# Edge lists loaded behind x, sort keys turned by halves, and a histogram of 64 by 100 columns

**Profiler page.** How to read it: one execution, slowest core, us unless ns; L and a number is a source line. 1 busy time by engine, 2 the same in 40 slices (tenths; PEclk the granted TensorE clock), 3 DMA queues, 4 the chain that set the end, 5 groups by cost and what they waited for, 6 DMA issues and landing times. The chain is left out here.

```text
span 5463.0 us, 68121 instructions
## 1 busy us (share of the span) xinstructions
PE 3627.1 (66%) x15969; PEld 2685.5 (49%) x15971; DVE 3843.9 (70%) x5768; ACT 2039.5 (37%) x7877; POOL 2625.9 (48%) x2633
## 2 busy tenths in 40 slices
PE   4465167366666666666666666269995555997998
PEld 2233056244444444444444444157995555335887
DVE  6988589588888888888888888575235798503111
ACT  1111200355555555555555555043551100322332
POOL 0000358777777777777777776603662200001332
PEclk9777555688888888888888888589996577998999
DMA  3100301788888888888888887533225000401111
GB/s 102 41 35 29 123 28 46 225 242 240 241 242 241 241 242 241 240 242 240 241 242 240 241 242 226 173 106 112 70 70 164 20 0 8 156 0 32 47 52 33
DMA packets 366122, 785.96 MB, mean 144 GB/s; under 512 B 66084, under 2 KB 211538, under 8 KB 365519
## 3 DMA queue, kind: packets, MB, share of 16 engines
q0 software_dynamic: 187264, 597.05, 38.4%
q1 hardware_dynamic: 178774, 187.93, 10.2%
HBM read 639.63 MB, written 146.06 MB: 144 GB/s over the span
## 5 line engine op out<-in xcount | busy, mean ns | idle before, releaser
L1054 POOL DMA_INDIRECT at_kv<-kv_table,at_index x1920 | 1814.7, 945 | 592.1 <-issue 551.4
L1087 PE MATMUL at_sums<-at_weighted,ident 128*128 128x264 f32 x3840 | 1305.1, 498 | 832.4 <-DVE at_weighted L1195 832.3
L1087 PEld LDWEIGHTS at_sums<-at_weighted,ident 128*128 128x128 f32 x3840 | 875.3, 239 | 1232.9 <-DVE at_weighted L1195 1037.4
L1139 ACT ACTIVATE at_state<-at_state,at_fade 128x33 f32<-128x33 f32 x3840 | 870.5, 310 | 136.6 <-DVE at_state L1205 131.2
L1176 DVE TENSOR_TENSOR at_product<-at_kv,at_query 128x1024 f32<-128x1024 f32 x480 | 585.9, 1221 | 220.8 <-DMA at_kv<-kv_table,at_index 217.2
L1183 DVE TENSOR_REDUCE at_score<-at_product 128x32 f32<-128x1056 f32 x480 | 601.3, 1253 | 49.8 <-DVE at_product L1176 0.5
L1195 DVE TENSOR_TENSOR at_weighted<-at_kv,at_power 128x1056 f32<-128x1056 f32 x480 | 598.3, 1246 | 0.0
L1078 PE MATMUL at_query<-q_all,ident 128*128 x960 | 351.9, 455 | 88.5 <-PEq L907 76.5
L1130 ACT ACTIVATE at_power<-at_gap 128x32 f32<-128x32 f32 x480 | 96.5, 201 | 789.5 <-DVE at_gap L1189 789.5
L1765 POOL IOTA routed_slots_node<- 128x50 f32 x1 | 0.2, 173 | 666.2 <-ACTq L1762 666.2
L1078 PEld LDWEIGHTS at_query<-q_all,ident 128*128 128x128 f32 x960 | 234.9, 245 | 148.4 <-issue 89.4
(11 more groups left out here) (582 smaller groups left out, 6212.4 us busy)
## 6 DMA issues: line engine op xcount, KB each, us to landing
part_states<-at_state SPq DMA_DIRECT2D x480, 136.0 KB, 3.5
at_kv<-kv_table,at_index POOLq DMA_INDIRECT x1920, 3.9
kv_table<-qkv_kv SPq DMA_DIRECT2D x50, 260.0 KB, 2.1
xn<-mixture_y SPq DMA_DIRECT2D x12, 896.0 KB, 8.9
mixture_w<-in_L_ffn_W SPq DMA_DIRECT2D x16, 512.0 KB, 9.3
routed_wd<-in_L_ffn_Wd SPq DMA_DIRECT2D x8, 1024.0 KB, 11.9
extra_states<-at_empty SPq DMA_DIRECT2D x1, 6800.0 KB, 35.3
jr_more<-extra_states SPq DMA_DIRECT2D x7, 952.0 KB, 7.0
```

Of the source, the lines that this page charges most:

```text
L1054: nc.gpsimd.indirect_dma_start(kv[:, u, j, :], None, kv_dram, bass.IndirectOffsetOnAxis(ap=index[:, u, j:j + 1], axis=0)).then_inc(gathere ...
L1087: last = nc.tensor.matmul(to, ident[:], weighted[:, u % RING, j, :], start=(j == 0), stop=(j == QUAD - 1))
L1139: last = nc.scalar.activation(state[:, u % SLOTS, at], state[:, (u - 1) % SLOTS, at], ACT.Copy, scale=fade[:, u % RING, h:h + 1])
```

**Timings so far.**

- median of 3 runs: 5464.13 us
- profiled execution: 5465.09 us, span 5463.0 us
- busy share: PE, DVE, ACT, POOL: 66%, 70%, 37%, 48%
- layer norm statistics on DVE: 26.86 us; end of the reciprocal 45.98 us
- first exchange of the sort: 72.80 us
- first and last transpose of the keys (PE): 232.3 and 529.5 us
- histogram products: 752.7 to 922.4 us
- 752 to 923 us, busy: PE, DVE, POOL: 162.4, 163.6, 151.5 us; POOL finishes 65 instructions; PE clock 0.50
- a POOL gather in that window, and after it: 2.3 to 2.4 us, and 0.95 us (with 0.30 us to issue)
- elsewhere, 50 products of 125 x 128 by 150 columns: 5.94 us; (5.94 - 0.33) / 49 = 114 ns each
- attention loop starts: 998.64 us

**Task.**

```python
def _L0_gnn_ref(h, row, col, ...):        # row = src, col = dst
    s = jnp.einsum('ehd,ehd->eh', q[row], k[col])
    m = jax.ops.segment_max(s, row, num_segments=n)
    p = jnp.exp(s - m[row])
    ...
    out = jax.ops.segment_sum(attn[:, :, None] * v[col], row, num_segments=n)

def _L1_gnn_ref(x, ...):
    ...
    deg = jax.ops.segment_sum(jnp.ones_like(src, dtype=x.dtype), dst, num_segments=N)

x = x + _L0_gnn_ref(_layernorm(x, axis=-1), src, dst, ...)
```

**Modification.** Three things. (1) The two memsets and two transfers of the edge lists move from the sort into `load_x`, behind x in the same queue, without a wait there. (2) Around each turn of the keys, the multiplication or exchange is done by halves of 1024 columns, TensorE is told of each half, and the first exchange behind the first turn of a merge starts with the left half while ScalarE still copies the right one. (3) The histogram takes 6 low bits (64 columns) as the stationary operand and 100 high values as the moving one; two products with the identity and a shifted identity put the 64 x 100 table together as 128 x 50.

```diff
-def load_x(nc, st, name, x_dram, x):
+def load_x(nc, st, name, x_dram, x, raw, edges, edges_loaded):
...
             nc.vector.memset(x[:, FULL:NB, :], 0.0).then_inc(zeroed, 1)
+            nc.vector.memset(raw[0][:], PAD_ROW - 1).then_inc(padded, 1)
+            nc.vector.memset(raw[1][:], 0).then_inc(padded, 1)
...
             sp.dma_start(x[0:TAIL, FULL, :], x_dram[FULL * P:N, :]).then_inc(loaded, 16)
+            sp.wait_ge(padded, 2)
+            for to, of in zip(raw, edges):
+                sp.dma_start(to[0:RP, 0:RE], of.rearrange("(p e) -> p e", p=RP)).then_inc(edges_loaded, 16)
             sp.wait_ge(loaded, 32)
...
-                sp.wait_ge(padded, 2)
-                sp.dma_start(raw[0][0:RP, 0:RE], src.rearrange("(p e) -> p e", p=RP)).then_inc(loaded, 16)
-                sp.dma_start(raw[1][0:RP, 0:RE], dst.rearrange("(p e) -> p e", p=RP)).then_inc(loaded, 16)
                 projection.store(sp)
...
-                nc.vector.memset(raw[0][:], PAD_ROW - 1).then_inc(padded, 1)
-                nc.vector.memset(raw[1][:], 0).then_inc(padded, 1)
...
+                def exchange_after_turn(half):
+
+                    dve.wait_ge(copied, state["turns"])
+                    exchange_in(SIDES[0], half)
+                    dve.wait_ge(half_out, state["turns"])
+                    exchange_in(SIDES[1], half)
+                    state["at"] = 1 - state["at"]
+
+                def exchange_before_turn(half):
+
+                    dve.wait_ge(exchanged, state["done"])
+                    for side in SIDES:
+                        exchange_in(side, half)
+                    for n in (2, 0):
+                        dve.wait_ge(exchanged, state["done"] - n)
+                        dve.sem_inc(to_turn, 1)
+                    state["at"] = 1 - state["at"]
+
                 def turn_keys():
 
-                    dve.sem_inc(to_turn, 1)
                     state["turns"] += 1
                     dve.wait_ge(half_turned, 2 * state["turns"] - 1)
                     to = keys[1 - state["at"]]
-                    nc.vector.tensor_copy(to[:, 0:SL // 2], turned[:, 0:SL // 2]).then_inc(half_out, 1)
-                    dve.wait_ge(half_out, 2 * state["turns"])
+                    nc.vector.tensor_copy(to[:, SIDES[0]], turned[:, SIDES[0]]).then_inc(copied, 1)
...
-                    link(nc.vector.tensor_scalar(keys[1 - state["at"]][:], keys[state["at"]][:], change[:, n:n + 1], None, ALU.mult))
+                    for side in SIDES:
+                        nc.vector.tensor_scalar(keys[1 - state["at"]][:, side], keys[state["at"]][:, side], change[:, n:n + 1], None,
+                                                ALU.mult).then_inc(to_turn, 1)
...
                     for m in range(n - 1, -1, -1):
-                        exchange(1 << m)
-                    dve.wait_ge(exchanged, state["done"])
+                        if m == n - 1 and m:
+                            exchange_after_turn(1 << m)
+                        elif m:
+                            exchange(1 << m)
+                        else:
+                            exchange_before_turn(1)
                     turn_keys()
...
-                    pe.wait_ge(to_turn, n + 1)
                     for c in range(CHUNKS):
+                        if c % (CHUNKS // 2) == 0:
+                            pe.wait_ge(to_turn, 2 * n + 1 + c // (CHUNKS // 2))
...
-                            last = nc.tensor.matmul(table[:, 0:NB], low_hot[:, u, :, t], high_hot[:, u, :, t], start=False, stop=False)
+                            last = nc.tensor.matmul(table[:, 0:2 * NB], low_hot[:, u, :, t], high_hot[:, u, :, t], start=False, stop=False)
...
+                pe.wait_ge(counts_ready, 1)
+                nc.tensor.matmul(whole[:, 0:NB], ident[0:LOWS, :], counts[:, 0, :], start=True, stop=False)
+                nc.tensor.matmul(whole[:, 0:NB], shift[:], counts[:, 1, :], start=False, stop=True).then_inc(joined, 1)
...
-                    nc.vector.tensor_tensor(low_hot[:, u], numbers[:], col_low[:, at].unsqueeze(1).to_broadcast([P, P, TILES]),
+                    nc.vector.tensor_tensor(low_hot[:, u], numbers[:, 0:LOWS, :], col_low[:, at].unsqueeze(1).to_broadcast([P, LOWS, TILES]),
                                             ALU.is_equal).then_inc(hot_ready, 1)
-                    nc.vector.tensor_tensor(high_hot[:, u], numbers[:, 0:NB, :], col_high[:, at].unsqueeze(1).to_broadcast([P, NB, TILES]),
+                    nc.vector.tensor_tensor(high_hot[:, u], numbers[:], col_high[:, at].unsqueeze(1).to_broadcast([P, 2 * NB, TILES]),
                                             ALU.is_equal).then_inc(hot_ready, 1)
...
+                dve.wait_ge(counted, GROUPS + 1)
+                nc.vector.tensor_copy(counts[:], table[:, 0:2 * NB].rearrange("p (b two) -> p two b", two=2)).then_inc(counts_ready, 1)
```

More of the change, by code:

```diff
@@ L182, in _ @@
             nc.scalar.activation(tmp[:], rstd[:], ACT.Sqrt).then_inc(root_ready, 1)
-def load_x(nc, st, name, x_dram, x):
+def load_x(nc, st, name, x_dram, x, raw, edges, edges_loaded):
     zeroed = st.sem(f"{name}_zeroed")
     loaded = st.sem(f"{name}_loaded")
+    padded = st.sem(f"{name}_padded")
     with nc.Block() as block:
@@ L338, in after, with sort_edges @@
             self.act_step(engine, self.STEPS - 1, 0, more=0)
-def sort_edges(nc, st, src, dst, scratch, raw, ident, iota_part, projection):
+def sort_edges(nc, st, loaded, scratch, raw, ident, iota_part, projection):
     assert N <= 1 << 13
@@ L362, in sort_edges @@
         turned = ctx.enter_context(nc.psum_tensor("so_turned", [P, SL], F32))
-        padded = st.sem("so_padded")
-        loaded = st.sem("so_loaded")
         chain = st.sem("so_chain")
@@ L368, in sort_edges @@
         half_turned = st.sem("so_half_turned")
+        copied = st.sem("so_copied")
         half_out = st.sem("so_half_out")
@@ L408, in _, with exchange_in @@
                 state = {"at": 0, "done": 0, "turns": 0}
-                def exchange(half, mirrored=False):
-                    if state["done"]:
-                        dve.wait_ge(exchanged, state["done"])
-                    of, to = (k[:].rearrange("p (n two h) -> p n two h", two=2, h=half)
+                def exchange_in(columns, half, mirrored=False):
+                    of, to = (k[:, columns].rearrange("p (n two h) -> p n two h", two=2, h=half)
                               for k in (keys[state["at"]], keys[1 - state["at"]]))
@@ L420, in exchange @@
                     state["done"] += 2
+                def exchange(half, mirrored=False):
+                    if state["done"]:
+                        dve.wait_ge(exchanged, state["done"])
+                    exchange_in(slice(0, SL), half, mirrored)
+                    state["at"] = 1 - state["at"]
+                SIDES = (slice(0, SL // 2), slice(SL // 2, SL))
+                def exchange_after_turn(half):
[5 more added lines that the diff above has]
+                def exchange_before_turn(half):
+                    dve.wait_ge(exchanged, state["done"])
+                    for side in SIDES:
[3 more added lines that the diff above has]
+                        dve.sem_inc(to_turn, 1)
                     state["at"] = 1 - state["at"]
                 def turn_keys():
-                    dve.sem_inc(to_turn, 1)
                     state["turns"] += 1
@@ L443, in _ @@
                     dve.wait_ge(exchanged, state["done"])
-                    link(nc.vector.tensor_scalar(keys[1 - state["at"]][:], keys[state["at"]][:], change[:, n:n + 1], None, ALU.mult))
+                    for side in SIDES:
+                        nc.vector.tensor_scalar(keys[1 - state["at"]][:, side], keys[state["at"]][:, side], change[:, n:n + 1], None,
+                                                ALU.mult).then_inc(to_turn, 1)
                     state["at"] = 1 - state["at"]
                     turn_keys()
+                    if n == 1:
+                        dve.wait_ge(copied, state["turns"])
+                        dve.wait_ge(half_out, state["turns"])
                     for m in range(n - 1, -1, -1):
-                        exchange(1 << m)
-                    dve.wait_ge(exchanged, state["done"])
+                        if m == n - 1 and m:
[4 more added lines that the diff above has]
+                            exchange_before_turn(1)
                     turn_keys()
+                    dve.wait_ge(copied, state["turns"])
+                    dve.wait_ge(half_out, state["turns"])
                     half = SL // 2
@@ L873, in __init__, with edge_lists @@
         self.line_dram = dram("part_quad_line", (2, 512), I32)
-def edge_lists(nc, st, parts, cols_dram, q_dram, q_all, ends_at, masks, iota_free, iota_part, degree):
+def edge_lists(nc, st, parts, cols_dram, q_dram, q_all, ends_at, masks, iota_free, iota_part, ident, degree):
+    LOWS = P // 2
     with ExitStack() as ctx:
@@ L887, in edge_lists @@
```

(38 more changed lines are left out.)

**Forecast.** Savings in three stages ahead of the attention loop were carried to the end unchanged, with VectorE alone pacing the histogram and GpSimd's gathers ending that stage. Rounded, 18 + 14 + 15 = 47 us gave 5417 us, range 5407 to 5436.

**Outcome.** The kernel now needs 0.55% more time.

The changed kernel takes 5495.84 us (5493.12 to 5496.87, 4 runs) against 5464.02 us (5462.52 to 5464.27) for the kernel before: ratio 1.0055, 95% interval 1.0043 to 1.0067. It is 32 us slower, where 47 us faster was forecast. The profiled execution took 5493.12 us, its span is 5491.0 us.

A forecast was written before the change was run, and what follows sets the result against it.

The forecast's parts named there:

- The edge loads: Start of the sort: edge lists loaded behind x arrive during the layer norm statistics, so the sort starts about 18 us earlier.
- The turns by halves: Sort, 14 turns of the keys: halves fill waits for TensorE and ScalarE, split exchanges pay 0.3 us each; net gain about 14 us.
- VectorE's part of the histogram: Histogram one-hots: at 0.52 ns an element, 4264 elements take about 2.53 us a group, against 1892 + 829 ns for 4628.
- The join: End of the histogram: the added join of the table lies within VectorE's slack.
- what held a product of TensorE: Histogram products: the 128-column weight load holds the 100 ns; 64 columns with 100 moving take about 83 ns, saving 18 us.
- The 83 ns: Histogram: expected time of a product with 64 stationary and 100 moving columns, leaving VectorE alone to set the pace.
- The worst case named in the prediction: Edge transfers delay x, 100 moving columns raise a product to 114 ns, split exchanges outweigh waits: 5480 us; slower given 0.01.
- GpSimd's chain: Gathers ending the histogram stage, 44.57 us after VectorE: one gather gets through per group, so the chain moves up with the histogram.

**Why the prediction was wrong.**

**Main cause.** The change swapped a 128 by 50 product for a 64 by 100 one. The moving operand of that product is read with a step of 52 bytes, and the time of a product followed the number of such columns: 100 ns for 50, 177 ns for 100. 62 groups of 26 products then took 286 us instead of 170. With the histogram of before put back and the rest of the change kept, the kernel took 5439.31 us beside 5474.35 for the kernel before; with the whole change it takes 5495.84 beside 5464.02. With both operands read contiguously and nothing else of it changed but the counted values and a clamp of the degree, it took 5407.2 us beside 5468.67. A slower kernel had been given a chance of 0.01.

**The edge loads: right.** About 18 us was forecast from loading the edges behind x. The first exchange of the sort moved from 72.80 to 54.69 us, 18.1 us. x came 0.5 us later (the layer norm statistics start at 27.35 instead of 26.86 us).

**The turns by halves: right, 14 us forecast, 16.2 measured** from the first to the last transpose of the keys. VectorE's wait for TensorE fell by 13.5 us over 14 turns and the one for ScalarE by 6.6, and the split exchanges and multiplications cost about 4.8 us: a half-width min takes 690 ns against 1225, as the 692 ns of another 512-column instruction had said.

**VectorE's part of the histogram: right.** 2.53 us a group was forecast, 1025 + 1506 ns measured. The 0.52 ns an element behind it is the slope between the two one-hots, (1892 - 829) / (3328 - 1300), with a fixed part of about 0.15 us each; 2721 ns over all 4628 elements would be 0.59. Where VectorE alone set the pace, with both operands contiguous, a group took 2.36 us, less than the 2.45 that the forecast of 4.9 us for two groups allowed. The join that puts the table together was taken as free, and its copy on VectorE took 0.24 us.

**The step that failed: what held a product of TensorE.** The prediction said that the weight load of 128 columns holds the 100 ns, so that a load of 64 with 100 moving columns would take 83 ns and the histogram would save 18 us, 15 in the sum. It took 177 ns, and the histogram 116.0 us more. Both halves fell. With the old 128 by 50 product and only its moving operand made contiguous, a burst of 26 products shrank from 2.64 to 1.93 us, with the load instruction unchanged: the moving read was what held it. With the load at 128 columns in both and the moving read strided, a product went from 100 ns at 50 columns to 179 ns at 100. And halving the load did not make it cheaper: its record grew from 145 to 203 ns. The 83 ns were right for a contiguous read alone (84 ns with both operands contiguous, at the same 1.2 GHz level at which that run began). The trace of the kernel before had the hint: 50 columns in 100 ns is 2 ns a column, while a later product of the same kernel, whose moving columns lie side by side, did 150 in 114 ns at the same granted clock of 0.50, 0.76 ns a column. The worst case named in the prediction took those 114 ns, from contiguous columns, as the price of 100 strided ones; from 2 ns a column it would have been 200 ns. Its 5480 us is nearer to the result than the forecast is, but not for its reasons: x was late by 0.5 us, and the split exchanges gave back 4.8 us and saved 20.

The Trainium skill, SBUF — State Buffer, section Door 1: The DMA port swizzle, notes that SBUF has 16-byte lines and that accesses which cross to a new line each time pay a penalty. The runs agree in direction: with the moving columns side by side a product fell from 177 to 129 ns, and from 102 to 74 ns in the 50-column form.

**The load: a real but second cost.** Padding the stationary operand to 128 columns brought the load's record back from 203 to 144 ns and left the products at 288 us in all, so the load did not bind behind a strided moving read. Behind a contiguous one it does: 129 ns a product with the strided 64-column load, 84 ns with a contiguous one, and only 74 ns with a strided load of 128 columns (50 moving). A strided load of 64 columns is thus slower than one of 128. The width alone does not do it: a contiguous load of 64 recorded 151 ns, at the same clock and behind the same strided moving read as the 203. The Trainium skill, TensorE: Matmul & The Clock Gate, section Weight-path perf modes, states that the fast weight load is on when the number of weights is 128 and the type is not FP32; this agrees in that 128 strided columns loaded in 144 ns, no longer than 64 contiguous ones (151) and well under 64 strided ones (203).

**GpSimd's chain: right in its rule, wrong in who ends the stage.** The prediction let a change of the histogram pass one for one to the end of GpSimd's gathers. Where VectorE stays busy that holds: the histogram of before with a contiguous moving operand was 12.6 us shorter, and the time from its first product to the attention loop's first gather fell by 12.2 us. In the changed kernel VectorE idles 130 us, the gathers are through 130 us before the attention loop, and the 76.2 us of gathers behind the histogram are replaced by 27.7 us of VectorE's masks and sums. So 48.5 of the 116 us are hidden: -36.2 + 116.0 - 48.5 = +31.3 us at the start of the attention loop. From there to the end it is 3.3 us the other way, and the medians differ by 31.8 us.

Open: how a product's time splits between step and number of columns was seen only at steps of 2 and 52 bytes. What holds the 74 ns of 50 contiguous columns was not tested. The four runs with an operand read contiguously are single runs, and their counts are other numbers; their differences are read from the trace of the histogram, not from the medians. A kernel that counts right would need VectorE to write the one-hots so that the columns of a product lie side by side, and what that costs VectorE was not measured.

**What to carry to other kernels.**

Before trading stationary for moving columns, find which of the two holds the product: divide the time per product by its moving columns and compare it with a contiguous product of the same kernel at the same clock. Do the same for VectorE's saving: 0.19 us a group on VectorE was bought with 2.0 us a group on TensorE (26 x 77 ns), in a loop where both were already busy for 95% of the time (162.4 and 163.6 of 171 us). Where two engines are balanced, cost the change on both, and ask which engine then ends the stage.

**What was not expected of the hardware.**

- A moving bf16 operand with a step of 52 bytes costs 1.8 to 2.0 ns a column at the half clock (177 / 100, 100 / 50), and the second 50 columns behind the same load 1.6 ns each (179 - 100 over 50); contiguous, 100 columns took 84 ns.
- A load of 64 strided columns is slower than one of 128: records of 203 and 144 ns, and 151 ns for 64 contiguous ones.
- The granted clock stayed at 0.50 (1.2 GHz) through the whole histogram of the changed kernel, with TensorE busy for 285.48 of 286 us:

```profile
716.00:1002.00 286.00, 285.48 (x1610) 285.48 (x1611) 155.75 (x155) 18.20 (x61) 147.54 (x120) 0.50 0.15 42
```

- It also stayed there with only the moving operand contiguous (busy for 190 of 190 us from 740 to 930 us), and through 62 groups of 128 by 50 products with the moving operand contiguous, in bursts of 1.93 us with 0.61 us of idle time. With 64 by 100 products and both operands contiguous it rose: it was 0.50 until 723.0 us and 1.00 (2.4 GHz) by 724 us. TensorE had been idle for 10.85 us until 719.17 us and then ran two groups nearly without a pause until 723.59. From 740 to 860 us it was 0.94 on average, with up to 1.0 us of idle time between bursts of 1.36 us. So a TensorE that is always busy did not get the full clock here, and one with pauses did; no run here says what decides it.
